# ScalarE preloads the last layer's mask into PSUM for every second transposed tile, and the softmax sums are turned before their reciprocal

## The diff under test

It does two things. For the T tiles 1 and 3 of each last-layer step, ScalarE copies the clamped mask into the PSUM bank (a new script entry "M", placed right behind ScalarE's work on the bank's previous contents), and the two identity products are left out. So that the key products add to what ScalarE wrote, the products of "R" now write all 128 partitions (the maxima tile is padded to 128 columns) and only the first of them has start set. And the softmax sums are transposed in 32x32 blocks by VectorE, the reciprocal is taken of one column for each block (two in the last layer), and a second transpose spreads it out again. Some waits of TensorE's jobs are stated for more of them than before.

```diff
-    8: dict(at=421.237, ..., halve=2.38),
-    9: dict(at=453.187, ..., halve=1.69),
+    8: dict(at=421.237, ..., halve=2.38, fill=(1, 3)),
+    9: dict(at=453.187, ..., halve=1.69, fill=(1, 3)),
...
+    users = [op for _, op in placed if op[0] in ("T", "R", "fc")]
+    fills = {users[n - 2]: ("M",) + op[1:] for n, op in enumerate(users)
+             if op[0] == "T" and op[3] in PLAN[op[1]].get("fill", ()) and op[2] + op[3]}
+    for _, op in placed:
+        script.append(op)
+        if op in fills:
+            script.append(fills[op])
...
-    NM3 = pl.new("minus_max_3", [P, 2, 2, 2, L3.depth], F32R, xn_at)
+    NM3 = pl.new("minus_max_3", [P, 2, 2, 2, P], F32R, xn_at)
+    RT = pl.new("reciprocals_turned", [P, 16], F32)
...  do_rows (TensorE)
-                        last = pe.matmul(bank[0:layer.depth, t * TOK + i * P:t * TOK + (i + 1) * P],
-                                         nm[:, t, i, :], IDR[:, :], start=True, stop=True)
+                        last = pe.matmul(bank[0:nm.shape[-1], t * TOK + i * P:t * TOK + (i + 1) * P],
+                                         nm[:, t, i, :], IDR[:, :], start=not covers or t + i == 0, stop=True,
+                                         skip_group_check=covers)
...  do_scores_t (TensorE)
-                bank = ab_free(("T", u, s, j))
+                filled = ("M", u, s, j) in at
+                if filled:
+                    pe.wait_ge(filled_done, fills[u, s, j] + 1)
+                    bank = AB[:, banks["T", u, s, j] % 2, :]
+                else:
+                    bank = ab_free(("T", u, s, j))
-                if masked:
+                if masked and not filled:
                     for h in (HI, LO):
                         pe.matmul(bank, IDR[:, :], mask_split(par)[:, h].rearrange("p k n -> p (k n)"),
                                   start=h == HI, stop=False)
...  ScalarE
+            def do_fill(u, s, j):
+                v = banks["T", u, s, j]
+                act.wait_ge(act_done, v - 1)
+                act.activation(AB[:, v % 2, :], mask_clamped(u % 2)[:, 1].rearrange("p k n -> p (k n)"),
+                               ACT.Copy).then_inc(filled_done, 1)
...  VectorE
-                dve.reciprocal(RC[:, cols], OB[:, g % 2, cols]).then_inc(recip_done, 1)
+            def do_turn_sums(u, o):
+                dve.wait_ge(av_done, steps[u, (o + 1) * layer.out_steps - 1] + 1)
+                wait(dve, norm_done, g)
+                dve.transpose(RC[:, :], OB[:, g % 2, 0:TOK]).then_inc(sums_turned, 1)
+            def do_recip(u, o):
+                sides = 2 if layer.name == 3 else 1
+                inverse = RT[:, 0:8 * sides].rearrange("p (b s) -> p b s", s=sides)
+                sums = RC[:, :].rearrange("p (b s r) -> p b s r", s=sides, r=32 // sides)[:, :, :, 0]
+                dve.wait_ge(sums_turned, g + 1)
+                dve.reciprocal(inverse, sums).then_inc(inverted, 1)
+                dve.wait_ge(inverted, g + 1)
+                dve.transpose(RC[:, :].rearrange("p (b s r) -> p b s r", s=sides, r=32 // sides),
+                              inverse.unsqueeze(3).to_broadcast([P, 8, sides, 32 // sides])).then_inc(recip_done, 1)
```

More of the change, by code:

```diff
@@ L111 @@
     7: dict(at=304.52, lead=6.32, rows=0.64, attend=[4.07, 5.49], normal=[1.89, 3.39, 4.57]),
-    8: dict(at=421.237, lead=6.62, rows=1.42, attend=[6.12, 6.42], normal=[2.47, 3.82, 5.62], halve=2.38),
-    9: dict(at=453.187, lead=6.55, rows=0.85, attend=[4.79, 6.69], normal=[2.85, 3.42, 4.62], halve=1.69),
+    8: dict(at=421.237, lead=6.62, rows=1.42, attend=[6.12, 6.42], normal=[2.47, 3.82, 5.62], halve=2.38, fill=(1, 3)),
+    9: dict(at=453.187, lead=6.55, rows=0.85, attend=[4.79, 6.69], normal=[2.85, 3.42, 4.62], halve=1.69, fill=(1, 3)),
 }
@@ L232, in make_script @@
     placed.sort(key=lambda x: x[0])
-    return [op for _, op in placed]
+    script = []
+    users = [op for _, op in placed if op[0] in ("T", "R", "fc")]
[5 more added lines that the diff above has]
+            script.append(fills[op])
+    return script
 class Weight:
@@ L285, in build @@
     scores, steps, groups, row_sets, norms, pieces, masks = {}, {}, {}, {}, {}, {}, {}
-    halves, gelus = {}, {}
+    halves, gelus, fills = {}, {}, {}
     jobs_before = {}
@@ L311, in build @@
             gelus[op[1:]] = len(gelus)
+        elif kind == "M":
+            fills[op[1:]] = len(fills)
         elif kind == "A":
@@ L510, in build @@
         sem("values_done"), sem("halved"), sem("av_done"), sem("recip_done"), sem("norm_done"))
+    sums_turned, inverted = sem("sums_turned"), sem("inverted")
+    filled_done = sem("filled_done")
     a_hi, a_lo, a_half, half_raw, half_high = (
@@ L630, in do_rows @@
                 bank = ab_free(("R", u, s))
+                covers = layer.row_tiles == 2
                 sets = scores[u, s + layer.row_steps - 1, 3]
@@ L657, in do_scores_t @@
                     last = pe.matmul(bank[:, kk * TOK:(kk + 1) * TOK], KS[0:layer.depth, par, blk, (k % 2) * P:(k % 2 + 1) * P],
-                                     stack_q(u, layer.depth, qt, q0, TOK), start=not masked, stop=not masked or kk == 1)
+                                     stack_q(u, layer.depth, qt, q0, TOK), start=not masked, stop=not masked or kk == 1,
+                                     skip_group_check=filled)
                 last.then_inc(act_ready, 1)
@@ L702, in job_inputs @@
                         pe.wait_ge(x_lo, b + 1)
-                    elif job == "K":
+                    else:
                         pe.wait_ge(c_lo, b + 1)
                     return
-                if job == "CT0":
+                if job[:2] == "CT":
                     pe.wait_ge(ln_done, norms[u] + 1)
-                elif job == "XT0" and name == 1:
+                elif job[:2] == "XT" and name == 1:
                     pe.wait_ge(y_ready, 2 * b + 2)
-                elif job == "XT0" and name == 2:
+                elif job[:2] == "XT" and name == 2:
                     pe.wait_ge(ln_done, norms[u] + 1)
-                elif job == "XT0":
+                elif job[:2] == "XT":
                     pe.wait_ge(ff_done, 2 * b + 2)
-                elif job == "FT0":
+                elif job[:2] == "FT":
                     pe.wait_ge(ln_done, norms[f"f{b}"] + 1)
[L716 to L720, removed]
+                elif job[0] == "Q":
+                    for n in range(2):
+                        pe.wait_ge(*lows(u, f"XT{n}"))
+                elif job[0] in "KV" and name == 1:
+                    for n in range(2):
+                        pe.wait_ge(*lows(u, f"CT{n}"))
+                elif job[0] in "KV":
                     pe.wait_ge(c_lo, ctx_splits[u] + 1)
-                if job[0] in "QKVO" and job[1] == "0":
+                if job[0] in "QKVO":
                     key = f"{job[0].lower()}{name}"
@@ L1005, in do_onehot @@
             def do_onehot(par, r):
-                if par == 0 and r == 0:
-                    act.wait_ge(ident_done, 2)
+                act.wait_ge(ident_done, 2)
                 dst = KS[ROW1:L0.depth, par, :, :].rearrange("p (a r f) n -> p a r (f n)", a=2, r=4)[:, :, r, :]
@@ L1013, in _ @@
             for op in script:
-                if op[0] == "T":
+                if op[0] == "M":
+                    do_fill(*op[1:])
+                elif op[0] == "T":
                     do_exp(*op[1:])
@@ L1075, in do_max @@
                 dve.tensor_reduce(dst, src, AX.X, ALU.max, negate=True).then_inc(maxima_done, 1)
-            def do_recip(u, o, half):
+            def do_turn_sums(u, o):
                 layer, g = UNITS[u][0], groups[u, o]
[L1080 to L1083, removed]
-                dve.reciprocal(RC[:, cols], OB[:, g % 2, cols]).then_inc(recip_done, 1)
+                dve.wait_ge(av_done, steps[u, (o + 1) * layer.out_steps - 1] + 1)
+                wait(dve, norm_done, g)
+                dve.transpose(RC[:, :], OB[:, g % 2, 0:TOK]).then_inc(sums_turned, 1)
+            def do_recip(u, o):
+                layer, g = UNITS[u][0], groups[u, o]
+                sides = 2 if layer.name == 3 else 1
[6 more added lines that the diff above has]
+                              inverse.unsqueeze(3).to_broadcast([P, 8, sides, 32 // sides])).then_inc(recip_done, 1)
             def do_normalise(u, o):
                 layer, g = UNITS[u][0], groups[u, o]
-                dve.wait_ge(recip_done, 2 * g + 2)
+                dve.wait_ge(recip_done, g + 1)
                 if layer.name == 0:
@@ L1109, in do_normalise_half @@
                 raw, high, low = AS_RAW[:, LO, o, cols], AS[:, HI, o, cols], AS[:, LO, o, cols]
-                dve.wait_ge(recip_done, 2 * g + 1 + half)
+                dve.wait_ge(recip_done, g + 1)
                 dve.tensor_tensor(raw, OB[:, g % 2, TOK + half * P:TOK + (half + 1) * P], RC[:, cols],
@@ L1275, in _ @@
                 elif op[0] == "N":
+                    if op[3] == 0:
+                        do_turn_sums(*op[1:3])
```

(4 more changed lines are left out.)

## The computation

```python
q = q.reshape(b, l, KVH, GROUPS, HD).transpose(0, 2, 3, 1, 4)
k = k.reshape(b, s, KVH, HD).transpose(0, 2, 1, 3)
scores = jnp.einsum('bkgld,bksd->bkgls', q, k) * scale
scores = scores + encoder_attention_mask[:, :, None, :, :]
attn = jax.nn.softmax(scores, axis=-1)
out = jnp.einsum('bkgls,bksd->bkgld', attn, v)
out = out.transpose(0, 3, 1, 2, 4).reshape(b, l, H)
out = out @ Wo + bo
x = out + hidden_state          # then a layer norm
```

## Baseline

| | before |
|---|---|
| median of 3 runs | 635.15 us (633.1 to 637.76) |
| profiled execution, its span | 637.3 us on core 1, the slowest of 8 (622.6 to 637.3) |
| granted clock, median of each die | 0.968 and 0.971 |
| PE busy, DVE busy, ACT busy, POOL busy | 585.9, 384.8, 340.6, 294.3 us |
| chain that ended last, by engine | PE 73%, POOL 6%, ACT 6%, DMA 6%, DVE 4% |

### One profiled run, no edit

The page is one execution under the profiler, slowest core; times in us unless marked ns, Lnnn a source line. Parts: engine busy times, 40 slices in busy tenths (PEclk is TensorE's granted clock), DMA queues, the critical chain, the costliest instruction groups (busy, mean ns, idle before and its releaser), DMA issues.

```text
span 637.3 us, 12037 instructions; the slowest of 8 cores (622.6 to 637.3 us)
## 1 busy us (share of the span) xinstructions
PE 585.9 (92%) x4664; PEld 447.0 (70%) x4664; DVE 384.8 (60%) x806; ACT 340.6 (53%) x615; POOL 294.3 (46%) x269
## 2 busy tenths in 40 slices
PE   3689999999999998989998899999999889999995
PEld 2555556566677667778876676899998777777763
DVE  3166677776865464345475588744743256776775
ACT  5535557576876577545736636553442444544450
POOL 4710234347146116795413753555743133954462
PEclk9659999999999999998997999999999989999999
DMA  4891224217213614883666655142530611600001
GB/s 128 212 244 40 70 72 104 65 45 191 77 62 116 165 45 152 243 225 119 166 166 200 144 167 194 29 154 70 163 92 1 166 46 56 166 1 2 1 26 41
DMA packets 36760, 70.50 MB, mean 111 GB/s; under 512 B 6764, under 2 KB 8640, under 8 KB 35424
## 3 DMA queue, kind: packets, MB, share of 16 engines
q1 hardware_dynamic: 34544, 57.94, 33.9%
q10 hardware_dynamic: 2160, 11.80, 5.3%
HBM read 51.22 MB, written 16.25 MB: 106 GB/s over the span
## 4 chain that ended last, share of the span: by engine, by line
PE 73%; POOL 6%; ACT 6%; DMA 6%; DVE 4%; issue 3%; SPq 2%; DVEq 0%; ACTq 0%; POOLq 0%
PE jobs L275 18%; PE attended L689 15%; PE scores_t L657 9%; PE scores L618 9%; PE scores_t L275 7%; PE scores_t L652 5%; PE scores L275 3%; PE attended L275 3%; ACT probs L865 2%; PE scores_t L636 2%; DMA weights_a_raw<-w_wq 1%; DVE minus_max L1075 1%; DMA query_stack<-bounce 1%; SPq L1662 1%; DMA mask_bytes<-key_mask 1%
## 5 line engine op out<-in xcount | busy, mean ns | idle before, releaser
L865 ACT ACTIVATE probs<-scores_t 128x512 f32<-128x512 f32 x256 | 146.5, 598 | 116.9 <-PE scores_t L657 111.8
L1075 DVE TENSOR_REDUCE minus_max<-scores 128x1 fp32r<-128x512 f32 (+1 forms) x192 | 125.6, 680 | 75.3 <-PE scores L618 74.9
L618 PE MATMUL scores<-key_stack,query_stack 97*128 97x512 f32 (+2 forms) x384 | 112.9, 355 | 10.2 <-issue 5.4
L657 PEld LDWEIGHTS scores_t<-query_stack,key_stack 101*128 101x128 f32 (+1 forms) x512 | 90.8, 194 | 36.6 <-ACT probs L865 15.5
L657 PE MATMUL scores_t<-query_stack,key_stack 101*128 101x256 f32 (+1 forms) x512 | 109.7, 300 | 5.5 <-ACT probs L865 4.6
L1084 DVE RECIPROCAL reciprocals<-attended 128x128 f32<-128x128 f32 x80 | 74.2, 941 | 39.9 <-PE attended L689 39.8
L618 PEld LDWEIGHTS scores<-key_stack,query_stack 97*128 97x128 f32 (+1 forms) x384 | 66.4, 197 | 32.7 <-DVE minus_max L1075 16.4
L689 PE MATMUL attended<-probs,values 128*32 128x256 f32 x1024 | 70.8, 396 | 3.3 <-ACT probs L865 3.0
L1065 DVE CUSTOM_DVE_ANT_0 scores<-scores,mask_clamped 128x256 f32<-128x256 f32 x128 | 51.5, 450 | 32.4 <-PE scores L618 31.9
L1347 POOL TENSOR_TENSOR natural<-natural 128x512 fp32r<-128x512 f32 (+1 forms) x28 | 35.1, 1253 | 61.6 <-ACT natural L921 43.5
L885 ACT ACTIVATE query_stack<-scores_t 5x512 fp32r<-5x512 f32 (+2 forms) x48 | 35.2, 734 | 34.3 <-PE scores_t L636 33.6
(11 more groups left out here) (183 smaller groups left out, 988.5 us busy)
## 6 DMA issues: line engine op xcount, KB each, us to landing
bounce<-natural SPq DMA_DIRECT2D x28, 512.0 KB, 3.7
query_stack<-bounce SPq DMA_DIRECT2D x48, 256.0 KB, 4.6
key_stack<-bounce SPq DMA_DIRECT2D x24, 256.0 KB, 5.4
ff_chunk_raw<-w_fc SPq DMA_DIRECT2D x16, 256.0 KB, 2.9
ff_chunk_raw<-w_proj SPq DMA_DIRECT2D x16, 256.0 KB, 3.3
key_stack<-bounce SPq DMA_DIRECT2D x24, 128.0 KB, 5.3
ctx_raw<-ctx SPq DMA_DIRECT2D x4, 512.0 KB, 5.1
weights_b_raw<-w_wk ACTq DMA_DIRECT2D x2, 1024.0 KB, 6.0
```

Of the source, the lines that this page charges most:

```text
L618: last = pe.matmul(SB[:, n % 2, i * layer.keys:(i + 1) * layer.keys], stack_q(u, depth, qt, q0 + i * P, P), keys, start=True, stop=True)
L657: last = pe.matmul(bank[:, kk * TOK:(kk + 1) * TOK], KS[0:layer.depth, par, blk, (k % 2) * P:(k % 2 + 1) * P], stack_q(u, layer.depth, qt, ...
L865: act.activation(PR[:, steps[u, s] % 2, j, :], AB[:, v % 2, :], ACT.Exp, scale=layer.scale).then_inc(act_done, 1)
L1075: dve.tensor_reduce(dst, src, AX.X, ALU.max, negate=True).then_inc(maxima_done, 1)
```

## A guess before measuring

The prediction took TensorE to bound the kernel where the mask acts. From 635.15 us it subtracted 7 for identity products, added 1 for other ScalarE work and subtracted 2 for reciprocals: about 627 us, range 620 to 634.

## Timing with the edit

The kernel now needs 0.64% less time.

| | before | after |
|---|---|---|
| median | 635.62 us (16 runs) | 632.04 us (16 runs) |
| ratio after / before | | 0.9936, 95% interval 0.9914 to 0.9958 |
| profiled execution, its span | 637.3 us, core 1 | 629.8 us, core 0 |
| PE, DVE, ACT busy in it | 585.9, 384.8, 340.6 us | 578.2, 360.0, 359.2 us |
| last layer (first identity product to the end) | 118.0 to 118.1 us on all eight cores | 113.0 to 113.4 us on seven cores, 116.5 us on core 0 |

What follows compares the result with a forecast made beforehand.

Steps and rivals of the forecast that it cites:

- TensorE is the bound in the last layer, at full clock: Last layer's window: TensorE busy for all 30 us at granted clock 1.00; ScalarE has 15.1 us of work, VectorE 22.5.
- Tile 3 gains little because the row copy comes last: Between R and the next step's first tile: a shorter tile 3 gains about 0.1 to 0.2 us, then waits.
- Tile 1 gains 0.3 to 0.35 us: Tile 1's key product starts near 546.1 instead of 546.41, behind exponential and fill on ScalarE: 0.3 to 0.35 us gained.
- Sum of the copies' own cost: Mask copies on ScalarE: 0.60 us each, 19 us in all; other ScalarE work in the way gives back about 1 us.
- The reciprocals give 1 to 2 us: VectorE loses some 38 us of work, at 0.9 us per group; 1 to 2 us gained, mostly at queued maxima and the end.
- The total: Whole kernel: 635.15 - 7 + 1 - 2 = about 627 us, range 620 to 634; faster by over 1% had chance 0.52.
- within 1%: Whole kernel's time changes by no more than 1%: chance 0.40, against 0.52 for faster and 0.08 for slower by over 1%.

## Review

### Why the prediction was wrong: the reciprocals gained nothing, and R became wider

The forecast was 627 us, 8 us less than before: two identity products less in each of 32 tiles (14.7 us at most), of which 7 us would be kept, 1 us given back by other ScalarE work, and 2 us gained by cheaper reciprocals. Measured were 632.04 against 635.62 us, ratio 0.9936 (0.9914 to 0.9958), about 4 us. The step that failed is the gain of 2 us from the reciprocals: made alone, that part of the change gave 0.2 us in the last layer and no measurable gain in the whole. The rest of the sum, 6 us, came out at 5.1 us in the last layer.

The main cause of the outcome is why so little of the 14.7 us is gained: in the last layer, which went from 118.1 to 113.0 us, the identity products of tile 3 had covered a chain of other work. It runs from R (TensorE's transposes of the row maxima) over ScalarE's copy of them into the query stack (the row copy) to the first tile of the next step. Taken out, the products leave TensorE waiting there. With the mask left out of tiles 1 and 3 altogether, so that ScalarE copied nothing, that layer still took 110.1 us, not the 103.4 us that the removed products come to.

- **TensorE is the bound in the last layer, at full clock.** Right: removing its products is what gained, and the mask copies alone (reciprocals as before) gave the ratio 0.9935, as much as the whole change. The granted clock was 1.00 in that stretch before and after.
- **Tile 3 gains little because the row copy comes last.** The mechanism was right, and the forecast of 0.1 to 0.2 us a step too high: R to the next step's first tile went from 1.40 to 1.43 or 1.44 us. What was overlooked is in the diff: R now writes 128 partitions, so its four weight loads have 128 columns instead of 99, and the row copy starts 0.70 us behind R's start instead of 0.60 us. With R narrow again the distance was 1.34 us, so that tile 3 gained 0.06 us, and the last layer took 112.0 instead of 113.0 us. The Trainium skill, page "TensorE: Matmul & The Clock Gate", section "LDWEIGHTS (loading the stationary operand)", says that such a load's time goes with the number of columns, columns / 1.2 in ns; as an estimate by that rule, 4 x 29 columns make 0.10 us, and the trace agrees: 0.52 instead of 0.42 us for the four loads.
- **Tile 1 gains 0.3 to 0.35 us.** In the first sequence, from whose rows this was worked out, its key products came 0.22 us earlier behind R (2.60 us instead of 2.82), and 0.32 us earlier (2.50 us) once R was narrow again: the step missed by the 0.10 us of the wide R. Over a whole step the gain depends on the sequence. In the first, the tile follows one S (a tile's natural scores) behind the tile that keeps its identity products, and its load waits 0.19 us for the mask copy; the step gained 0.13 us in all (6.12 to 5.99), where it gained 0.40 us with no copy (5.72). In the second sequence the products with the values stand between and hide the copy: the step gained 0.39 us (5.73) with the copy as without it. A second part of the loss: key products that start behind a wait have no products ahead that cover their weight load, so the pair of them lasts 0.50 us and not 0.41. The Trainium skill, page "TensorE: Matmul & The Clock Gate", section "Step-by-step: what each phase is for", describes this covering, the next load running while earlier products stream; the trace agrees.
- **Sum of the copies' own cost.** ScalarE's 32 copies of 0.602 us (forecast 0.60, right) took back 113.0 - 110.1 = 2.9 us of TensorE's gain, not by their 19.3 us of work but where the tile stood too close; 0.86 us of it fell in a single step (6.50 us with the copies, 5.64 us without). In the forecast's books: 14.7 us removed; 2.9 us taken back by the copies, 1.0 us by the wide R, and the rest, 14.7 - 5.1 - 2.9 - 1.0 = 5.7 us, by the uncovered row copy. This last figure is a remainder, not a measurement, and it takes the other two as independent.
- **The reciprocals give 1 to 2 us (2 in the sum).** This step failed. Alone they gave the ratio 1.0005 (0.9973 to 1.0036) and 0.2 us in the last layer; the interval would still allow 1.7 us in the whole. The estimate of 0.9 us for a group had no row behind it: a group took 0.445 + about 0.2 + 0.446 us, 1.1 us. VectorE's busy time fell by 24.8 us and not by 38. But TensorE hardly waited for VectorE (0.5 us in the last layer of core 4 before), and at the very end the output products of TensorE, not the reciprocals, set when the second half starts (5.92 us behind the sums before, 5.96 after). The Trainium skill, page "Vector Engine (DVE) Microarchitecture Reference", section "3.8 The reshape front-end and per-opcode configuration", has the 32x32 transpose sustain one element per cycle and lane; the trace has one size only, 0.445 us for 256 elements of a lane, next to 0.42 us for a product of two tiles of that size, so it does not contradict this but cannot show the rate.
- **The total.** 5.1 us in the last layer against 6 forecast, 0.2 us from the reciprocals there against 2. The measured 632.04 us lies in the stated range of 620 to 634 us, but the change of 4 us was half of the one forecast, and "within 1%" had been given the lesser chance.

What stays open: how much of the 5.7 us could be had. R placed one tile earlier did uncover tile 3's pair in the second sequence (two pairs saved, 0.93 us a step), but the same move cost the kernel before 5.9 us by itself. Its timelines show R waiting for the row maxima and tile 2 for the exponential on its bank, which explains a part of that. A placement without these waits was not tried.

### What to carry to other kernels

Products taken from a busy TensorE are gained only where nothing else had been running behind them: before counting them, look from each of the removed instructions for the next wait on another engine and measure how much of its latency they cover (here 1.40 us from R, the transposes of the row maxima, to the first tile that needs them, with only 0.06 us to spare). Where a step has two such places, price them apart, since one may give the whole and the other nothing. A side effect of making the saving possible, such as a wider operand, belongs in the sum when it stands on that chain, and work taken from an engine that TensorE seldom waits for belongs there as zero until a wait in the trace speaks for more (here 24.8 us less of VectorE's time gave 0.2 us).

### What the runs showed of the hardware that was not expected

- A ScalarE copy of 128x512 fp32 from SBUF into PSUM takes 601 to 603 ns, as long as the exponential from PSUM to SBUF (598 ns).
- 29 more columns in each of R's four weight loads cost 0.10 us on the chain from R to the next step's first tile, and 1.0 us of 113.0 in the last layer.
- A VectorE transpose of 128x256 fp32 in 32x32 blocks takes 445 ns from PSUM and 446 ns with a source that is repeated along the row; a reciprocal of 128x128 took 941 ns, one of 128x16 0.25 us.
- In the profiled execution with the change, TensorE of one core stood idle for 1.84 us without a wait that the profile shows, and its granted clock was 0.62 in the 3.8 us behind it; the last layer of that core took 116.5 instead of 113.0 us.
